# Fewer useless products at the first norm, and table loads moved in ScalarE's queue, in a two-layer vision tower

## The diff under test

The first norm's products of ones go from 16 to 9. The load of the exponential's table moves ahead of `feature_hi(0)` in the first attention and ahead of `feature_hi(2)`, behind the last Gelu of the first expert stage, in the second. The load of the Gelu's table moves ahead of `feature_hi(1)`, behind ScalarE's last work of the first attention.

```diff
             def attention(layer):
                 s = A[layer]
-                if layer == 0:
-                    load_table(ACT.Exp)
                 act.wait_ge(x_lo_ready, 4 * (2 * layer + 1))
                 for k in range(layer, 3):
                     copy(*three_times(k)).then_inc(s["x_thrice"], 1)
-                if layer:
-                    load_table(ACT.Exp)
                 for hf in range(2):
...
             act.wait_ge(blank_ready, 9)
             act.wait_ge(early_in, 16)
+            load_table(ACT.Exp)
             feature_hi(0)
             attention(0)
+            load_table(ACT.Gelu)
             feature_hi(1)
-            load_table(ACT.Gelu)
             keep_rows(0, EXPERTS0)
...
                     act.activation(hid0[:, u % 2, hf * HALF:(hf + 1) * HALF], up0_bank(u, hf), ACT.Gelu,
                                    bias=cl[:, LATE_AT["b1"][0] + u:LATE_AT["b1"][0] + u + 1]).then_inc(hid0_ready, 1)
+            load_table(ACT.Exp)
             feature_hi(2)
             attention(1)
...
 BUSY_AT_START = 6
-BUSY = [16, 5, 9, 8]
+BUSY = [9, 5, 9, 8]
 BUSY_BEFORE_OUTPUTS = 4
```

## The computation

```python
h = _L0_tok_ref(x, L0_tok_W_proj, L0_tok_b_proj)
h = jnp.concatenate([jnp.broadcast_to(cls_tok, (h.shape[0], 1, h.shape[2])), h], axis=1)
h = h + _L0_attn_ref(_layernorm(h, axis=-1), ...)   # softmax over 37 tokens, 12 heads, rotary
h = h + _L0_ffn_ref(_layernorm(h, axis=-1), ...)    # exact gelu, 4 experts, the best one kept
h = h + _L1_attn_ref(_layernorm(h, axis=-1), ...)   # softmax in a window of 6 on either side
h = h + _L1_ffn_ref(_layernorm(h, axis=-1), ...)    # 16 experts, the best 4 mixed
return h
```

## The kernel as it stood

| what | value |
|---|---|
| median of 3 runs | 309.87 us (309.43 to 310.24) |
| the profiled execution's own time | 309.24 us |
| its span in the profile | 307.4 us |
| TensorE busy | 295.0 us, 96% |
| VectorE busy | 235.2 us, 77% |
| ScalarE busy | 151.4 us, 49% |
| GpSimd busy | 120.7 us, 39% |
| share of the chain that ended last: TensorE | 81% |
| the same: VectorE | 10% |

### One profiled run, no edit

The page is one execution under the profiler, slowest core; times in us unless marked ns, Lnnn a source line. Parts: engine busy times, 40 slices in busy tenths (PEclk is TensorE's granted clock), DMA queues, the critical chain, the costliest instruction groups (busy, mean ns, idle before and its releaser), DMA issues.

```text
span 307.4 us, 5927 instructions
## 1 busy us (share of the span) xinstructions
PE 295.0 (96%) x2299; PEld 275.7 (90%) x2299; DVE 235.2 (77%) x495; ACT 151.4 (49%) x305; POOL 120.7 (39%) x138
## 2 busy tenths in 40 slices
PE   7989999999999999999989999997999999999995
PEld 7988988886999999998878789887999999999994
DVE  3678966786979698898954568777979798796775
ACT  5628932417333333420891241687655555665561
POOL 5062296633500656102249421300556537451012
PEclk9999999999999999999999999999999999999999
DMA  7999336203006252004042500007797976935002
GB/s 252 418 367 328 99 121 241 93 0 104 0 2 249 111 177 106 2 0 143 2 141 92 192 3 2 1 0 222 227 299 212 277 251 181 318 105 161 0 2 59
DMA packets 12267, 42.76 MB, mean 139 GB/s; under 512 B 1392, under 2 KB 2112, under 8 KB 11600
## 3 DMA queue, kind: packets, MB, share of 16 engines
q1 hardware_dynamic: 8608, 27.37, 26.4%
q0 software_dynamic: 3536, 14.95, 14.6%
q10 hardware_dynamic: 96, 0.06, 0.1%
HBM read 41.89 MB, written 0.49 MB: 138 GB/s over the span
## 4 chain that ended last, share of the span: by engine, by line
PE 81%; DVE 10%; ACT 3%; issue 2%; DMA 1%; POOL 1%; SPq 0%; DVEq 0%; ACTq 0%
PE ps L617 77%; DVE hid_lo L1255 2%; PE ps L750 2%; DMA px_raw<-in_x 1%; PE ps L781 1%; DVE hn L1297 1%; DVE stats L1267 1%; DVE hn L1255 1%; DVE hid L1255 1%; ACT gate_bc L1053 1%; POOL rstd L473 1%; DVE hn L1631 1%; DVE prod L1692 1%; POOL factor L467 1%; ACT lin L1173 1%
## 5 line engine op out<-in xcount | busy, mean ns | idle before, releaser
L496 POOL TENSOR_TENSOR f<-f_raw,f 128x386 fp32r<-128x386 f32 (+2 forms) x76 | 75.1, 1017 | 80.3 <-DMA f<-in_ffn 43.7
L617 PE MATMUL ps<-x_hi,f 128*128 128x296 f32 x288 | 64.3, 304 | 1.0 <-ACT act L1204 1.0
L617 PE MATMUL ps<-x_rest,f 128*128 128x296 f32 x288 | 62.5, 298 | 0.0
L617 PE MATMUL ps<-f,hid_hi 128*128 128x384 f32 (+1 forms) x270 | 55.4, 325 | 0.8 <-DVE hid_lo L1255 0.4
L1255 DVE TENSOR_TENSOR hid_lo<-hid,hid_hi 128x592 fp32r<-128x592 f32 (+1 forms) x49 | 44.1, 903 | 12.6 <-ACT hid_hi L1053 11.8
L617 PEld LDWEIGHTS ps<-x_hi,f 128*128 128x128 f32 x288 | 45.9, 189 | 1.8 <-ACT act L1204 1.3
L617 PEld LDWEIGHTS ps<-x_rest,f 128*128 128x128 f32 x288 | 46.7, 188 | 0.0
L617 PEld LDWEIGHTS ps<-f,hid_hi 128*128 128x128 f32 x270 | 42.4, 181 | 1.3 <-DVE hid_lo L1255 0.7
L1151 ACT ACTIVATE hid<-ps,cl 128x296 f32<-128x296 f32 x48 | 24.3, 508 | 39.2 <-PE ps L617 32.3
L617 PE MATMUL ps<-x_lo,f 128*128 128x296 f32 x144 | 43.0, 299 | 0.0
L1204 ACT ACTIVATE act<-ps,cl 128x296 f32<-128x296 f32 x44 | 22.1, 508 | 35.9 <-PE ps L617 35.6
(11 more groups left out here) (172 smaller groups left out, 525.2 us busy)
## 6 DMA issues: line engine op xcount, KB each, us to landing
f_raw<-in_ffn SPq DMA_DIRECT2D x8, 769.0 KB, 4.2
f<-in_ffn POOLq DMA_DIRECT2D x8, 769.0 KB, 4.8
f_raw<-in_ffn SPq DMA_DIRECT2D x4, 1344.0 KB, 6.1
f<-in_ffn POOLq DMA_DIRECT2D x4, 1344.0 KB, 7.5
gate_bc<-values_by_rows SPq DMA_DIRECT2D x14, 296.0 KB, 5.3
f_raw<-in_ffn SPq DMA_DIRECT2D x8, 288.0 KB, 6.0
f<-in_ffn POOLq DMA_DIRECT2D x8, 288.0 KB, 4.9
gate_bc<-values_by_rows SPq DMA_DIRECT2D x14, 148.0 KB, 6.3
```

The source lines that it names most:

```text
L496: last = pool.tensor_tensor(lo[:, at:to], raw[:, at:to], hi[:, at:to].bitcast(F32), ALU.subtract)
L617: return pe.matmul(o, lhs, rhs, start=start, stop=stop, skip_group_check=True)
```

## A guess before measuring

The prediction took TensorE, busy 96% of the span, to set the end. From 309.87 us it took 1.76 (first norm), 0.8 (second attention) and 0.1 us (first Gelu), giving 307.2 us, range 306.5 to 308.5.

## Measured

Faster: a run takes 0.87% less time than it did.

| | before | after |
|---|---|---|
| median | 309.74 us (309.43 to 310.51, 6 runs) | 307.07 us (306.49 to 308.43, 6 runs) |
| the profiled execution's own time | 309.24 us | 306.7 us |
| its span | 307.4 us | 304.9 us |
| TensorE busy | 295.0 us | 294.0 us |
| table loads in the lines of `load_table` | 3 | 3 |

The ratio is 0.9913, 95% interval [0.9889, 0.9936]: 2.67 us less, inside the range, faster as forecast. The interval of the ratio stands for 2.0 to 3.4 us.

A forecast was written before the change was run, and what follows sets the result against it.

The forecast's parts named there:

- The sum: Whole kernel: 309.87 us less 1.76, 0.8 and 0.1 us for the three gains, giving 307.2 us.
- The first norm: With nine products the rows set the pace; the first attention starts 2.33 - 0.57 = 1.76 us earlier.
- The lead lasts: Stages behind the first attention's start, where TensorE is hardly ever idle, should keep the 1.76 us.
- The second attention: Without the table load ahead, ScalarE's copies are ready at 155.2 us, only TensorE's queue is in front: about 0.8 us saved.
- The first Gelu: The load in front of it comes while TensorE has the next products queued; its move is given 0.1 us.
- A fall of the granted clock: Expectation for no products of ones: if they hold the clock, the first attention's products take up to 6 us more.
- The first exponential's load: Before the first attention: no load in the trace, since only three were made; no gain in the sum.

## Review

### Why the prediction was right

**The main cause.** Two delays on TensorE's way went away. At the first norm, 16 products that nobody reads kept it from the turning until about 21 us (the first transpose starts at 20.91) although the rows to be turned were ready from about 18.6 us on. With nine it is free at 18.75 us, and the first attention starts 1.80 us earlier (22.93 to 21.13). This is the larger part: with that cut alone the kernel took 307.49 us beside 309.48, ratio 0.9932 [0.9918, 0.9945]. At the second attention a table load of 1.28 us stood ahead of the eighth copy that releases the scores. With that load alone moved into a pause of ScalarE the scores came 0.96 us earlier, and the kernel took 308.47 us, ratio 0.9965 [0.9951, 0.9978]. The ratios of all three parts multiply to 0.9932 x 0.9965 x 0.9999 = 0.9896, inside the interval of the whole, 0.9913 [0.9889, 0.9936].

**The sum, forecast 2.66 us, measured 2.67 us.** That they meet so closely is luck. The interval reaches from 2.0 to 3.4 us, and the terms were off by 0.04, 0.15 and -0.1 us, which partly cancel; the rest was lost between the stages (below).

**The first norm, forecast 1.76 us, measured 1.80 us.** The forecast took the distance from the last row to the first product from the third norm, where the rows already set the pace (0.57 us). It is 0.56 us now. The neighbouring stage of the same shape was the right ruler: not the 2.30 us by which TensorE was free earlier, but the last row decided.

**The lead lasts.** The forecast reasoned that a TensorE busy 96% of the span passes a head start on. With the cut alone the second attention still started 1.75 us earlier. With the whole change the 1.80 us were 1.66 us there, 2.61 us at the second attention's scores (with its own 0.95 us added), and 2.5 us at the end of the span: small losses of about 0.1 us at a time, whose cause stays open.

**The second attention, forecast 0.8 us, measured 0.95 us** with the whole change and 0.96 us alone. The idle time of 0.89 us that the profile put down to issue was the wait for the copies; it ended 0.10 us behind the eighth (156.70 and 156.80). The term was sized slightly low: it was less than the gap itself, and the copies, ready 1.5 us earlier, took the whole gap of 0.89 us off the path; the score product now starts 0.07 us before the modelled end of the one in front of it. The other 0.6 us of the 1.5 lie unused: the eighth copy ends at 153.53 us and the scores start at 154.19, when TensorE's own queue has come to them.

**The first Gelu, forecast 0.1 us, measured 0.** With the Gelu's table load moved alone the ratio was 0.9999 [0.9986, 1.0012]; ScalarE waited for TensorE instead (0.63, 0.40 and 0.34 us), and the first Gelu came 2.75 us behind the rounding in both orders. In the kernel before, that table load had filled slack that nobody saw, since a busy row shows no wait.

**A fall of the granted clock** did not come with nine products: the clock was full in every slice. The danger was real. With no useless product at all, TensorE stood idle 3.04 us, the granted clock was 0.50 from about 19.3 to about 26 us, and the kernel took 308.31 us, ratio 0.9961, which gives back about 1.5 us. The expectation of that run priced such a fall at up to 6 us, by doubling all the attention's first products, and that price was several times too high: 1.35 us was lost at the first value product. The clock was full again from about 26 us on, so that only the first twenty products paid, 5.05 us instead of 3.10. Of these 1.95 us, 0.54 us came back, because TensorE no longer met two waits that it has with nine, for VectorE (until 25.73 us) and for ScalarE (until 27.36 us).

**The first exponential's load** was none: an activation (0.20 us before, 0.19 us after) and no load. ScalarE's copies ran behind the load of the Gelu's and of the exponential's table with no load of their own: in the kernel after those loads start at 62.40 and 135.63 us, the roundings behind them at 68.23 and 144.12, and the whole trace has no loads but the three in line 1057 and one at 0.7 us. So here a load could be placed ahead of the roundings, and at no price where ScalarE pauses there (6.99 us in front of the second attention's). The move of this first call was not run alone. In the kernel before, its activation (22.95 us) stood ahead of 1.10 us in which ScalarE waited for VectorE, so hardly anything could be won by it.

### What to carry to other kernels

Where an engine is kept busy with useless products, count them so that the last one ends at about the time when the first real input is ready. Too many delay the real work (sixteen instead of nine cost 1.8 us, less than the 2.3 us of the seven products, because the last input then sets the pace), and too few can let the clock fall (with none instead of nine it was granted at 0.50 for about 6.7 us, which cost 1.5 us or a little more). Only sixteen, nine and none were tried here. With nine TensorE still waited 0.39 us for the last row, so one more, at 0.34 us, would most likely have cost nothing (an estimate). Move a table load into a pause of its engine, and expect a gain only where another engine idles behind the work that the load delayed; ask whether that other engine's input would be there at all. Price each such move by that gap in its own stage, not by its duration: two loads of the same 1.28 us were worth 0.96 us and nothing.

### What the runs showed of the hardware

With no products of ones the granted clock read 1.00 up to 19.20 us, the 3.04 us of idle included, 0.58 from 19.20 to 19.40, 0.50 from there to 26.00, 0.88 from 26.00 to 26.25, and 1.00 from there to 31 us. So it fell 0.5 to 0.7 us behind the first transpose (18.73), and in the lengths of the transposes of whole tiles this shows: the first four, from 18.73 on, took 0.27 to 0.30 us, the next four, from 19.38 on, 0.42 to 0.48 us.

With nine products of ones, 0.05 us between the last of them (15.60 + 3.15 = 18.75) and the first transpose (18.80), and the same ten transposes, the clock read 1.00 from 15 to 31 us, and the same eight took 0.27 to 0.33 us. The two kernels differ only in the nine products, so the sparseness of the transposes alone did not bring the fall. Whether the idle time did or the work that was missing, and where between zero and nine the border lies, was not tried.
